# Transformer block in f32: query and key projection by groups of four heads, rotary by a row swap, parts copied inside SBUF

### Which function is being tuned?

```python
q, k, v = x @ Wq + bq, x @ Wk + bk, x @ Wv + bv          # each to (b, 16 heads, 2048, 16)
q = q * cos_pos + rotate_half_interleaved(q) * sin_pos   # pairs (2i, 2i+1) of a head turned by an angle
k = k * cos_pos + rotate_half_interleaved(k) * sin_pos
probs = softmax(einsum('bhqd,bhkd->bhqk', q, k) / sqrt(16))
ctx = einsum('bhqk,bhkd->bhqd', probs, v)
x = layernorm(x + ctx)
x = layernorm(x + sigmoid(xr @ Wr) * (relu(xk @ Wk2) ** 2 @ Wv2))
```

### What does the change do?

Query and key columns are laid out in groups of four heads ("quads", 64 rows of q over 64 rows of k), so one 128-row product per 512 tokens serves four heads; there are eight quads. Only quad 0 and the v of the first batch entry (12 products) are projected before head 0's maxima; the other 36 products follow one by one between the ring operations of the opening. ScalarE evacuates all products. Quad 0's rows are swapped in pairs by DMA, turned on VectorE in two halves of 1024 tokens, cut, and copied from SBUF into head 0's stack by small transfers. Quads 1 to 7 are stored raw in DRAM, read back straight and swapped, and turned and cut on GpSimd: quad 1 in the opening, a later one during four heads. The stacks are filled from these cuts in SBUF, 12 transfers of 16 rows per head. The context of a head lies in a ring of four buffers, the tokens of the first load and of the residual share a buffer, and the score banks follow a plain count of three. The rows of maxima, the order of work within a head and the feed-forward end stay.

```diff
-            load_x(0) ... load_x(3)
-            for n in range(A_GROUPS):
...
-                if n >= BLOCKS:
-                    load_stacks(n - BLOCKS, n - BLOCKS)
-                store_parts(n)
-            load_neg(ring_len(OPENING[:OPENING.index(("neg", 0, 0)) + 1]), 0)
+            def swap(n):
+                sp.wait_ge(evacuated, n + 1)
+                t = slice(n * TOK, (n + 1) * TOK)
+                for e in range(2):
+                    sp.dma_start(swapped[e::2, t], raw[1 - e::2, t]).then_inc(swap_in[n // 2], DMA)
+            def load_part(h, part, t):
+                buf, side, row = h % STACKS, h // QUAD % 2, h % QUAD * HEAD_DIM
+                for band, (a, c) in enumerate(BANDS):
+                    rows = slice(band * HEAD_DIM, (band + 1) * HEAD_DIM)
+                    if a == part:
+                        sp.dma_start(q_stack[rows, buf, t], cuts[row:row + HEAD_DIM, side, a, t])\
+                            .then_inc(stack_in[buf], DMA)
...
+                    if c == part:
+                        sp.dma_start(k_stack[rows, buf, t], cuts[QUAD_ROWS + row:QUAD_ROWS + row + HEAD_DIM, side, c, t])\
+                            .then_inc(stack_in[buf], DMA)
...
+            for i in range(2):
+                for part, signal in enumerate((high_ready, mid_ready, low_ready)):
+                    sp.wait_ge(signal, i + 1)
+                    for _ in load_part(0, part, half_of(i)):
+                        pass
+            others = (x for h in range(1, QUAD) for x in load_stacks(h))
+            for n, (kind, g, t) in enumerate(WORK):
+                if kind == "qk" and g > 0:
+                    store_raw(n)
+                    for _ in range(3):
+                        next(others, None)
+                    if (g, t) == (1, BLOCKS - 1):
+                        load_raw(1)
+            load_neg(0)
...
+            for h in range(LAST):
+                load_neg(h + 1)
+                if h % QUAD == 0 and 2 + h // QUAD < QUADS:
+                    load_raw(2 + h // QUAD)
+                if h + STACKS < ALL_HEADS:
                     sp.wait_ge(scores_ready, (h + 1) * UNITS)
+                    sp.wait_ge(quad_ready, (h + STACKS) // QUAD)
+                    for _ in load_stacks(h + STACKS):
+                        pass
...
         def _(pe):
+            n = 0
+            while n < BEFORE_MAXIMA:
+                project(n)
+                n += 1
...
+            for k, op in enumerate(op for op in OPENING if op[0] != "cut"):
+                for _ in ring_ops([op], k):
+                    pass
+                if n < len(WORK):
+                    project(n)
+                    n += 1
+            pe.wait_ge(evacuated, len(WORK))
+            for h in range(ALL_HEADS):
...
+                period(h)
...
         def _(pool):
+            turn_quad(1)
+            cut_quad_high(1)
+            cut_quad_mid(1)
+            cut_quad_low(1)
             cut_maxima(0)
...
+            for h in range(ALL_HEADS - 2):
+                lay_v(h + 2)
+                add_context(h)
+                g = 2 + h // QUAD
+                if g < QUADS:
+                    if h % QUAD == 0:
+                        turn_quad(g)
+                    if h % QUAD == 1:
+                        cut_quad_high(g)
+                    if h % QUAD == 2:
+                        cut_quad_mid(g)
+                    if h % QUAD == 3:
+                        cut_quad_low(g)
+                cut_maxima(h + 2)
...
         def _(dve):
+            def turn_half(i):
+                t = half_of(i)
+                dve.wait_ge(tables_in[i], 2 * DMA)
+                dve.wait_ge(swap_in[i], 4 * DMA)
+                dve.wait_ge(evacuated, 2 * (i + 1))
+                dve.tensor_tensor(raw[:, t], raw[:, t], cos_s[:, t], ALU.mult)
+                dve.tensor_tensor(swapped[:, t], swapped[:, t], sin_s[:, t], ALU.mult).then_inc(products, 1)
+                dve.wait_ge(products, i + 1)
+                dve.tensor_tensor(raw[:, t], raw[:, t], swapped[:, t], ALU.add).then_inc(rot_ready, 1)
+            turn_half(0)
+            cut_rest(0)
+            turn_half(1)
+            cut_low(0)
+            cut_rest(1)
+            cut_low(1)
```

More of the change, by code:

```diff
@@ L31 @@
 TOK = 512
+HALF = SEQ // 2
 BLOCKS = SEQ // TOK
 TILES = SEQ // P
-DVE_LOWS = 5
-CUT_BUFS = 3
 TPB = TOK // P
 ALL_HEADS = BATCH * HEADS
+LAST = ALL_HEADS - 1
+A_GROUPS = BATCH * BLOCKS
 PARTS = 3
[L39 to L42, removed]
+BANDS = [(a, c) for a in range(PARTS) for c in range(PARTS - a)]
+LOADS = 2 * len(BANDS)
+ROWS = len(BANDS) * HEAD_DIM
 ROWS_M = ROWS + PARTS
@@ L47 @@
 DMA = 16
+QUAD = 4
+QUADS = ALL_HEADS // QUAD
+QUAD_ROWS = QUAD * HEAD_DIM
+QUAD_STEPS = 6
 STACKS = 4
-SLIP = 54
+STAGES = 8
 UNITS = TILES * BLOCKS
-LOADS = len(Q_BANDS) + len(K_BANDS)
-SCORE_CREDIT = 3
+SCORE_BANKS = 3
 PV_CREDIT = 2
@@ L56 @@
 MAX_UNITS = 2 * TILES
-RING_PER_HEAD = MAX_UNITS + 2
 LEAD = 3
@@ L61, with projections @@
 CTX_CYCLE = 2
+CTX_BUFS = 4
 TURN_CYCLES = (5, 7, 14)
 R_CYCLE = 10
-POOL_OUT = BATCH * BLOCKS - 2
+POOL_OUT = A_GROUPS - 2
 EARLY_BLOCKS = len(TURN_CYCLES)
[L66 to L76, removed]
+def projections():
+    for b in range(BATCH):
+        first = b * QUADS // BATCH
+        yield from (("qk", first, n) for n in range(BLOCKS))
+        yield from (("v", b, n) for n in range(TILES // 2))
+        for g in range(first + 1, first + QUADS // BATCH):
+            yield from (("qk", g, n) for n in range(BLOCKS))
@@ new lines, with period_ops @@
+WORK = list(projections())
+BEFORE_MAXIMA = BLOCKS + TILES // 2
+STORED = {(g, n): s for s, (g, n) in enumerate((g, n) for kind, g, n in WORK if kind == "qk" and g > 0)}
+def period_ops(h):
+    for kt in range(TILES):
+        ops = []
+        if kt == CTX_CYCLE and h > 0:
+            ops.append(("ctx", h - 1, 0))
+        if kt == NEG_CYCLE and h < LAST:
+            ops.append(("neg", h + 1, 0))
+        for u in (2 * kt + EARLY, 2 * kt + EARLY + 1):
+            if u < MAX_UNITS:
+                if h + 1 <= LAST:
+                    ops.append(("max", h + 1, u))
+                    if u == MAX_UNITS - 1:
+                        ops.append(("cut", h + 1, 0))
+            elif h + 2 <= LAST:
+                ops.append(("max", h + 2, u - MAX_UNITS))
+        yield ops
@@ new lines, with ring_len @@
+OPENING = [("max", 0, u) for u in range(MAX_UNITS)] + [("cut", 0, 0)]
+OPENING += [("max", 1, 0), ("max", 1, 1), ("neg", 0, 0)] + [("max", 1, u) for u in range(2, EARLY)]
+def ring_len(ops):
+    return sum(kind != "cut" for kind, _, _ in ops)
+RING_BASE = [ring_len(OPENING)]
+NEG_READ = [ring_len(OPENING[:OPENING.index(("neg", 0, 0)) + 1])]
+CTX_READ = []
+for _h in range(ALL_HEADS):
+    _ops = [op for ops in period_ops(_h) for op in ops]
+    if _h > 0:
+        CTX_READ.append(RING_BASE[_h] + ring_len(_ops[:_ops.index(("ctx", _h - 1, 0)) + 1]))
+    if _h < LAST:
+        NEG_READ.append(RING_BASE[_h] + ring_len(_ops[:_ops.index(("neg", _h + 1, 0)) + 1]))
+    RING_BASE.append(RING_BASE[_h] + ring_len(_ops))
@@ L79, in build, with stacked @@
+RING_TOTAL = RING_BASE[ALL_HEADS] + 1
+CTX_READ.append(RING_TOTAL)
+def stacked(h):
+    return DMA * LOADS * (h // STACKS + 1 + (h % STACKS == 0))
 def build(nc, x_tok, x_ch, w_qk, b_qk, w_v, b_v, w_rkv, mu, cos_t, sin_t, ident, ident_h, out):
-    parts_d = nc.dram_tensor("qk_parts", (BATCH * P, 2, PARTS, 2, SEQ), BF16, kind="Internal").ap()
+    raw_d = nc.dram_tensor("qk_raw", (QUADS, P, SEQ), F32, kind="Internal").ap()
     with ExitStack() as ctx:
@@ L129, in build @@
[L129 to L136, removed]
@@ L184, in build @@
         low_ready = sem("low_ready")
-        parts_out = [sem(f"parts_out{i}") for i in range(CUT_BUFS)]
+        quad_step = sem("quad_step")
+        quad_ready = sem("quad_ready")
         stack_in = [sem(f"stack_in{i}") for i in range(STACKS)]
@@ L243, in z_block @@
             return z_all[:, t:t + TPB, n // BLOCKS, :]
[L245 to L305, removed]
         @block.sync
@@ new lines, in load_stacks, with store_raw, load_raw @@
+            def load_stacks(h):
+                for part in range(PARTS):
+                    yield from load_part(h, part, slice(0, SEQ))
+            def store_raw(n):
+                _, g, t = WORK[n]
+                s = STORED[g, t]
+                sp.wait_ge(evacuated, n + 1)
+                sp.dma_start(raw_d[g, :, t * TOK:(t + 1) * TOK], stage[:, s % STAGES, :])\
+                    .then_inc(stage_out[s % STAGES], DMA)
+            def load_raw(g):
+                for n in range(BLOCKS):
+                    s = STORED[g, n]
+                    sp.wait_ge(stage_out[s % STAGES], (s // STAGES + 1) * DMA)
+                if g == 1:
+                    sp.wait_ge(low_ready, 2)
+                else:
+                    sp.wait_ge(quad_ready, g - 1)
+                sp.dma_start(raw, raw_d[g, :, :]).then_inc(raw_in, DMA)
+                for e in range(2):
```

(204 more changed lines are left out.)

456 lines of the change are left out of this document (165 added, 291 removed).

### What does the profiler show before the change?

How to read it: one execution, slowest core, us unless ns; L and a number is a source line. 1 busy time by engine, 2 the same in 40 slices (tenths; PEclk the granted TensorE clock), 3 DMA queues, 4 the chain that set the end, 5 groups by cost and what they waited for, 6 DMA issues and landing times.

```text
span 1654.3 us, 47865 instructions
## 1 busy us (share of the span) xinstructions
PE 1595.5 (96%) x21312; PEld 683.9 (41%) x21312; DVE 1443.4 (87%) x1491; ACT 1168.3 (71%) x2184; POOL 217.0 (13%) x270
## 2 busy tenths in 40 slices
PE   8858999999999999999999999999999999999997
PEld 4421444444444444444444444444444444443475
DVE  5999888898898898898898998898889989986687
ACT  2441677777777777777777777777777777778542
POOL 4547000000000000000000000000000000001155
PEclk9885899999999999999999999999999999999999
DMA  3344400000000000000000000000000000000011
GB/s 126 114 137 175 129 22 21 22 21 21 21 21 22 21 21 22 21 20 20 18 19 19 17 19 21 21 22 21 21 21 21 21 21 22 2 2 2 1 39 64
DMA packets 36334, 57.70 MB, mean 35 GB/s; under 512 B 5408, under 2 KB 27168, under 8 KB 36128
## 3 DMA queue, kind: packets, MB, share of 16 engines
q1 hardware_dynamic: 34432, 51.53, 9.5%
q10 hardware_dynamic: 1696, 3.12, 0.5%
HBM read 37.46 MB, written 16.78 MB: 33 GB/s over the span
## 4 chain that ended last, share of the span: by engine, by line
PE 85%; DVE 9%; ACT 2%; issue 2%; DMA 1%; SPq 0%; ACTq 0%; POOLq 0%; DVEq 0%; POOL 0%
PE score_ps L547 27%; PE pv_ps L462 27%; PE ring_ps L437 26%; DVE tile_max L938 2%; ACT region L685 2%; DVE ctx_all L879 1%; PE ring_ps L445 1%; DVE region L880 1%; PE score_ps L600 1%; PE ring_ps L511 1%; DMA k_stack<-qk_parts 1%; PE ring_ps L410 1%; DVE ctx_all L878 1%; DVE ctx_all L1013 1%; DVE region L900 1%
## 5 line engine op out<-in xcount | busy, mean ns | idle before, releaser
L938 DVE TENSOR_REDUCE tile_max<-ring_ps 128x1 f32<-128x1024 f32 x1024 | 1207.5, 1220 | 130.6 <-PE ring_ps L437 127.5
L685 ACT ACTIVATE region<-score_ps 128x512 f32<-128x512 f32 x2048 | 1066.9, 602 | 308.1 <-PE score_ps L547 307.5
L437 PE MATMUL ring_ps<-k_stack,q_stack 96*32 96x512 bf16 x8192 | 804.8, 390 | 17.6 <-DMA k_stack<-qk_parts 11.4
L547 PE MATMUL score_ps<-q_stack,k_stack 99*32 99x512 bf16 x8192 | 797.9, 381 | 7.5 <-ACT region L685 3.3
L462 PE MATMUL pv_ps<-region,v_aug 128*32 128x512 f32 x4096 | 529.9, 592 | 0.0
L547 PEld LDWEIGHTS score_ps<-q_stack,k_stack 99*32 99x32 bf16 x8192 | 222.5, 95 | 368.3 <-ACT region L685 183.5
L437 PEld LDWEIGHTS ring_ps<-k_stack,q_stack 96*32 96x32 bf16 x8192 | 219.8, 97 | 356.1 <-DVE tile_max L938 184.7
L462 PEld LDWEIGHTS pv_ps<-region,v_aug 128*32 128x32 f32 x4096 | 125.1, 110 | 103.9 <-ACT region L685 1.6
L813 POOL TENSOR_TENSOR neg_cuts<-neg_max,zeros 128x16 bf16<-128x16 f32 x32 | 7.1, 220 | 888.1 <-DVE neg_max L929 888.1
L410 PE MATMUL ring_ps<-region 128*128 128x512 f32 x128 | 66.5, 674 | 20.0 <-ACT region L651 11.5
L657 ACT ACTIVATE region<-ctx_all 128x2048 bf16<-128x2048 f32 x8 | 15.3, 1910 | 72.4 <-DVE ctx_all L884 52.9
(11 more groups left out here) (70 smaller groups left out, 572.7 us busy)
## 6 DMA issues: line engine op xcount, KB each, us to landing
qk_parts<-region SPq DMA_DIRECT2D x8, 1536.0 KB, 7.5
q_stack<-qk_parts SPq DMA_DIRECT2D x32, 192.0 KB
k_stack<-qk_parts SPq DMA_DIRECT2D x32, 192.0 KB
region<-x_ch SPq DMA_DIRECT2D x8, 512.0 KB, 5.7
q_stack<-qk_parts SPq DMA_DIRECT2D x32, 128.0 KB
k_stack<-qk_parts SPq DMA_DIRECT2D x32, 128.0 KB
region<-x_tok SPq DMA_DIRECT2D x2, 2048.0 KB, 12.6
out<-region SPq DMA_DIRECT2D x8, 512.0 KB, 2.9
```

Of the source, the lines that this page charges most:

```text
L437: mm = pe.matmul(slot[g:g + VCOLS, c * TOK:(c + 1) * TOK], q_stack[0:ROWS, buf, qt * P + g:qt * P + g + VCOLS], k_stack[0:ROWS, buf, lo:lo ...
L547: mm = pe.matmul(score_ps[bank][g:g + VCOLS, :], k_stack[0:ROWS_M, buf, kt * P + g:kt * P + g + VCOLS], q_stack[0:ROWS_M, buf, j * TOK:(j ...
L685: act.activation(probs[:, kt % 2, j, :], score_ps[score_bank(n)[0]][:, :], ACT.Exp, scale=SCALE).then_inc(exps_done, 1)
L938: dve.reduce_max(tile_max[:, parity, unit // 2, unit % 2:unit % 2 + 1], slot[:, :], AX.X)\
```

### What were the times without the change?

| what | value |
|---|---|
| time, median of 3 runs | 1656.05 us (1655.74 to 1656.16) |
| the profiled execution: its time, its span | 1656.13 us, 1654.3 us |
| TensorE busy | 1595.5 us (96%) |
| VectorE busy | 1443.4 us (87%) |
| ScalarE busy | 1168.3 us (71%) |
| GpSimd busy | 217.0 us (13%) |
| chain that ended last: TensorE, VectorE, ScalarE, issue, DMA | 85%, 9%, 2%, 2%, 1% |

### What happened to the run time?

| | before | after |
|---|---|---|
| time, median | 1655.98 us (1655.74 to 1656.16) | 1617.32 us (1616.09 to 1619.28) |
| the profiled execution: its time, its span | 1656.13 us, 1654.3 us | 1618.3 us, 1615.9 us |
| TensorE busy | 1595.5 us (96%) | 1573.1 us (97%) |
| VectorE busy | 1443.4 us | 1356.1 us |
| GpSimd busy | 217.0 us | 315.6 us |

A forecast was written before the change was run, and what follows sets the result against it. TensorE was taken to bound both the heads and the changed opening. Head 0 was to begin at 44 + 79 + 7 = 130 us, 42 us earlier, giving 1656 - 42 = 1614 us, range 1600 to 1636.

The forecast's parts named there:

- Head 0's stack at 44 us: Before head 0: projecting, swapping, turning and cutting quad 0, then the last small transfers into its stack, ending near 44 us.
- 36 steps at 2.2 us, 79 us, with TensorE as the bound: In the opening: 36 steps of one maximum unit and one product, 2.2 us each, 79 us, bounded by TensorE, not VectorE.
- About 7 us for the low clock, the last store and the negated maxima: In the opening: a few low-clock steps after the wait, the last store and transfers of negated maxima, about 7 us.
- the way to a slower kernel: In the opening: granted clock stays 0.50, 36 steps of 4.4 us, head 0 near 206 us, time 1690 us; slower chance 0.06.
- GpSimd off the path: In the heads: some 33 us more GpSimd work per four heads, off the path; quad 1 done near 105 us, before the maxima.
- The first term: Before head 0: its stack, from projection to the last small transfers, ready near 44 us.
- the second: In the opening: 36 steps of one maximum unit and one product at 2.2 us, 79 us.
- the third: In the opening: low-clock steps after the wait, the last store and the negated maxima's transfers, about 7 us.

### Why was the prediction right, and which term was off?

The forecast was 1614 us (1600 to 1636), and 1617.32 us was measured. The main cause is the one it named: the first head begins earlier, at 134.4 instead of 171.9 us, which is 37.5 of the 38.4 us between the two spans, and the rest of the kernel keeps its length (1482.4 us before, 1481.5 us after). Head 0 begins earlier because VectorE has less to do in front of it: 11.9 us of work instead of 82.0 us, so its last cut for head 0 ends at 33.0 instead of 103.9 us. It now turns and cuts four heads. Before, it turned the sixteen heads of the batch entry, half of the next entry's tokens besides, took v products out of PSUM, and lost about 32 us beside GpSimd. That VectorE's work there reaches the time nearly one to one was shown by a run: with 34.1 us of it put back the kernel took 32.3 us longer. How the 70.9 us divide is read from the trace alone. Copying the parts inside SBUF instead of through DRAM adds 13.4 us, and 46.9 us of these 84.4 us are given back since 36 products now run between the maxima.

- *Head 0's stack at 44 us.* The forecast had the cutting end at about 37 us and the last small transfers at 44 us. The cutting ended at 33.0 us and the stack was ready at 40.15 us; the copies were held by their issue, 24 transfers at 0.63 us, one behind the other from 23.5 to 38.7 us. With the parts of the first four heads sent through DRAM again the kernel took 19.5 us longer, 11.2 us of it because the stack came later.
- *36 steps at 2.2 us, 79 us, with TensorE as the bound.* The bound was right: without 24 of the products the kernel took 31.1 us less. The size was wrong, and this is the one term that was mis-sized: a step took 2.46 us, so 36 took 88.6 us and not 79. The prediction added a product among its own kind (1.7 us) and a unit (0.5 us), but the change between the two kinds costs about 0.3 us a step. With two units and then two products in turn, a step took 2.31 us and the kernel 5.8 us less. That the 1.7 us for a product held, 1.71 us where products follow each other, was luck: it was had by dividing 10.05 us by the six products of a block, but that row holds only the four of q and k (16 matmuls), the first of them slow. A whole block of the kernel before, with its v products, took 10.32 us once running (from 20.52 to 30.84 us), which gives the same 1.72 us:

```profile
7.20 10.04 PE L410 MATMUL ring_ps<-region 128*128 128x512 f32 x16 [7.20 <-DMA region<-b_qk]
...
20.52 7.03 PE L410 MATMUL ring_ps<-region 128*128 128x512 f32 x16
...
30.84 7.03 PE L410 MATMUL ring_ps<-region 128*128 128x512 f32 x16
```

- *About 7 us for the low clock, the last store and the negated maxima.* It was 5.7 us: 134.40 - 40.15 - 88.6. The first step took 4.3 us instead of 2.46 us, after a wait of 10 us, and from 30 to 45 us the granted clock was 0.66. From 45 to 120 us it was 1.00, so the way to a slower kernel, an opening at the clock of 0.50 throughout, didn't come about.
- *GpSimd off the path.* The forecast counted eight operations of 4.06 us, 33 us per four heads. There are seven and not eight (the section on the change miscounts them too), and they took 25.7 us: two are casts of 1.89 us, the others took 4.1 to 4.6 us. The second group of four heads began at 65.1 us and was done at 90.9 us, earlier than the 105 us of the forecast. GpSimd then stood idle for 29.6 us until the maxima were there. Without the turning of the six later quads the kernel took 1618.4 us, no difference.

The first term was 4 us too long, the second 9.6 us too short and the third 1.3 us too long, so head 0 begins 4.4 us later than forecast and the time is 3.3 us above it; part of that closeness is luck, errors that cancel.

One question was not put in the forecast: does the gain need the products between the maxima? It doesn't. With all 48 products in front the kernel took 3.5 us more than the changed one, because TensorE then works while it would wait for the stack, and the maxima run at VectorE's 1.2 us a unit behind it.

### What carries over to other kernels?

When a long stage has one limit throughout, look at what stands in front of it, and ask what its first piece needs. Preparing that piece alone and moving the rest to an engine that is idle in the long stage was worth here 84 us of early start, of which 47 went to the products that bound the opening anew. Ask, too, why the preparation is as long as it is: of 82 us of VectorE work before, about 32 were lost beside GpSimd, and 23 (12 of the 32 among them) went to tokens that the first head didn't need. When work of two kinds is put in turn on TensorE, price the step as it runs in turn, or make the turns longer.

### What did the runs show of the hardware that was not expected?

- In the kernel before, a VectorE operation with two SBUF inputs on 128x1024 elements took 1.23 us alone, but 5.08 us (from 77.92 us) beside a TENSOR_TENSOR on 128x2048 that GpSimd had begun at 76.86 us: it ended 1.1 us after GpSimd's, and so did the others. With GpSimd idle, as in the turning of the first four heads after the change, all took 1.22 to 1.23 us. About 32 of the 70.9 us by which the last cut came earlier are this. The Trainium skill, "SBUF — State Buffer", section "Who interferes with whom", says that a VectorE instruction with two SBUF inputs contends with a GpSimd instruction that reads SBUF; the trace agrees, with 5.08 against 1.23 us. The maxima, which read PSUM, kept their 1.22 us under GpSimd.
- With the parts of the first four heads sent through DRAM, six transfers of together 768 KB into the 96 rows of the two stacks landed 10.8 us after the last was issued (10.6 us in the kernel before, for transfers of the same form), and the DMA engines were busy for a share of 0.20 meanwhile; in the kernel after, the last copy of 32 KB within SBUF landed in 1.94 us:

```profile
41.00:51.00 10.00, 0.00 (x0) 0.00 (x0) 0.00 (x0) 0.00 (x0) 0.00 (x0) 0.50 0.20 65
```

  The Trainium skill, "DMA: Bandwidth & Descriptors", section "Why a DMA increments its semaphore by 16 and not by 1", says that a transfer uses the largest number of engines, up to 16, that divides the slowest dimension of both sides. By that page the two transfers of three repeats of 16 rows go to 3 engines each, and 3/16 = 0.19 is an estimate of the share while they run; the measured 0.20 agrees with it, but no run here changed the form alone.
- With the products in front, the granted clock was 0.55 from 93 to 138 us although TensorE was busy 37.2 of 45 us with 32-column units. That is mostly the lower of its two levels, 0.50; in the 48 us of products before it was 1.00. VectorE set the pace there, busy 43.3 of the 45 us.
